# A Householder reflector step with its column scaled by 1/mu, pair instructions and a product on TensorE for wcol

### Which function is being tuned?

```python
def _L2_gnn_ref(features, A, W1, b1, W2, b2):
    deg = jnp.sum(A, axis=0) + jnp.sum(A, axis=1) - jnp.diagonal(A)
    d_inv_sqrt = jnp.where(deg > 0, jax.lax.rsqrt(deg), 0.0)
    L = jnp.diag(deg) - A
    L_norm = d_inv_sqrt[:, None] * L * d_inv_sqrt[None, :]
    _, U = jnp.linalg.eigh(L_norm)
    agg = jnp.einsum('mn,bnd->bmd', U.T, features)
    h = jax.nn.relu(agg @ W1 + b1)
    out = h @ W2 + b2
    return jnp.einsum('nm,bmd->bnd', U, out)
...
h = jnp.maximum(_layernorm(x, axis=-1), 0.0)
x = x + _L0_gnn_ref(h, adj, L0_gnn_W1, L0_gnn_b1, L0_gnn_g1, L0_gnn_be1, L0_gnn_W2, L0_gnn_b2, L0_gnn_g2, L0_gnn_be2)
```

### Which lines change?

The column's scale 1/mu times the mask (gm) takes the place of the products with 1/beta; u and A u are one pair instruction of two columns, and so are u/h and A u/h. The scalars of the correction of wx come from a product of wcol with the column on TensorE instead of from two more columns of the first product, and A is updated in one go before the next root is read. GpSimd makes two products a step instead of five. The filler products stand in five places of the step, with other counts.

```diff
-            FILL_X, GROWTH, FILL_Q, FILL_ROWS = 1792, 5, 512, 256
+            FILL_X, GROWTH, FILL_Q, FILL_ROWS, FILL_PART = 1280, 5, 256, 768, 256
...
             def update(n, middle):
-                rows = rows_of(n)
-                prow = rows[1][:, n:P]
+                along_u, along_au = (row[:, n:P] for row in rows_of(n))
                 v.wait_ge(prow_ready, n + 1)
-                nc.vector.scalar_tensor_tensor(dot[:, :], prow[:, 1:2], beta[:, :], s_[:, :], ALU.mult, ALU.add).then_inc(by_dve, 1)
                 link.sync()
-                nc.vector.scalar_tensor_tensor(A1[:, n:P], prow, utcol[:, :], A[:, n:P], ALU.mult, ALU.subtract).then_inc(half_ready, 1)
+                link.mark(nc.vector.scalar_tensor_tensor(dot[:, :], along_au[:, 1:2], beta[:, :], s_[:, :], ALU.mult, ALU.add))
+                nc.vector.scalar_tensor_tensor(A1[:, n:P], along_au, utcol, A[:, n:P], ALU.mult, ALU.subtract).then_inc(half_ready, 1)
                 middle()
-                v.wait_ge(by_pool, 4 * n + AU)
-                v.wait_ge(by_dve, dot_of(n))
-                link(nc.vector.scalar_tensor_tensor(wc0[:, :], utcol[:, :], dot[:, :], X3[:, n + 1, 3:4], ALU.mult, ALU.subtract))
-                link.mark(nc.vector.tensor_tensor(wcol[:, :], wc0[:, :], tau[:, n:n + 1], ALU.mult))
-
-            def update_rest(n):
-
-                nc.vector.scalar_tensor_tensor(A[:, n:P], rows_of(n)[0][:, n:P], wcol[:, :], A1[:, n:P], ALU.mult, ALU.subtract).then_inc(a_ready, 1)
+                link.sync()
+                link(nc.vector.tensor_tensor(rho[:, :], dot[:, :], tau[:, n:n + 1], ALU.mult))
+                nc.vector.scalar_tensor_tensor(wcol[:, :], utcol, rho[:, :], tau_au, ALU.mult, ALU.subtract).then_inc(wcol_ready, 1)
+                v.wait_ge(half_ready, n + 2)
+                v.wait_ge(wcol_ready, n + 2)
+                nc.vector.scalar_tensor_tensor(A[:, n:P], along_u, wcol[:, :], A1[:, n:P], ALU.mult, ALU.subtract).then_inc(a_ready, 1)
...
                 v.wait_ge(mu_ready, n + 1)
-                link.mark(nc.vector.reciprocal(rmu[:, :], mu[:, :]))
-                v.wait_ge(by_pool, 4 * n + RHO)
-                link.mark(nc.vector.scalar_tensor_tensor(took[:, :], rho[:, :], before_u, before_au, ALU.mult, ALU.subtract))
+                nc.vector.reciprocal(rmu[:, :], mu[:, :]).then_inc(rmu_ready, 1)
+                link.mark(nc.vector.tensor_scalar(sg[:, :], alpha, 0.0, -0.5, ALU.is_ge, ALU.add))
+                v.wait_ge(rmu_ready, n + 1)
+                link.mark(nc.vector.scalar_tensor_tensor(mu2[:, :], rmu[:, :], sigma, mu[:, :], ALU.mult, ALU.add))
+                link.sync(1)
+                link.mark(nc.vector.tensor_tensor(half_alpha[:, :], sg[:, :], alpha, ALU.mult))
                 v.wait_ge(wx_ready, n + 1)
-                link.mark(nc.vector.tensor_scalar(sg[:, :], alpha, 0.0, -0.5, ALU.is_ge, ALU.add))
-                link.sync(2)
-                link.mark(nc.vector.scalar_tensor_tensor(mu2[:, :], rmu[:, :], sigma, mu[:, :], ALU.mult, ALU.add))
-
-                link.sync(2)
-                nc.vector.scalar_tensor_tensor(wx[:, :], utcol[:, :], took[:, :], pC[:, 0:1], ALU.mult, ALU.subtract).then_inc(wx_kept, 1)
-                link.sync()
+                nc.vector.scalar_tensor_tensor(wx, X3[:, n, 2:3], from_wcol, from_half, ALU.mult, ALU.subtract).then_inc(wx_kept, 1)
+                link.sync(1)
                 link.mark(nc.vector.tensor_tensor(beta[:, :], mu2[:, :], sg[:, :], ALU.mult))
-                if n:
-                    link.sync(1)
-                    update_rest(n - 1)
-                link.sync()
-                nc.vector.reciprocal(rb[:, :], beta[:, :]).then_inc(by_dve, 1)
-
-
-                link.mark(nc.vector.scalar_tensor_tensor(h[:, :], beta[:, :], alpha, sigma, ALU.mult, ALU.add))
-                nc.vector.scalar_tensor_tensor(u, e1, beta[:, :], xm, ALU.mult, ALU.add).then_inc(u_ready, 1)
+                link.sync(1)
+                link.mark(nc.vector.scalar_tensor_tensor(h[:, :], mu2[:, :], half_alpha[:, :], sigma, ALU.mult, ALU.add))
+
+                v.wait_ge(wx_kept, n + 1)
+                v.wait_ge(a_ready, n + 1)
+                link.sync(1)
+                nc.vector.scalar_tensor_tensor(X3[:, n + 1, 2:4], IAQ[:, n + 1:n + 2 + P:P], beta[:, :], X3[:, n, 0:4:3], ALU.mult, ALU.add).then_inc(u_ready, 1)
                 link.sync()
                 link.mark(nc.vector.reciprocal(hinv, h[:, :]))
-                v.wait_ge(by_dve, rb_of(n))
-                link.mark(nc.vector.tensor_tensor(rbh[:, :], xl[:, :], rb[:, :], ALU.mult))
-
+                v.wait_ge(below_made, gm_of(n))
+                link.sync()
+                link.mark(nc.vector.scalar_tensor_tensor(xh[:, :], xm, hinv, gm[:, :], ALU.mult, ALU.mult))
                 v.wait_ge(along_ready, n + 1)
                 link.mark(nc.vector.scalar_tensor_tensor(s_[:, :], beta[:, :], along_1, along_x, ALU.mult, ALU.add))
+                v.wait_ge(u_ready, n + 1)
+                link.mark(nc.vector.tensor_tensor(scaled_[:, :], X3[:, n + 1, 2:4], hinv.broadcast_to([P, 2]), ALU.mult))
+                v.wait_ge(below_made, wxm_of(n))
                 link.sync(1)
-                link.mark(nc.vector.tensor_tensor(xh[:, :], rbh[:, :], hinv, ALU.mult))
-                v.wait_ge(by_pool, 4 * n + PART)
-                link.mark(nc.vector.tensor_tensor(utcol[:, :], u, hinv, ALU.mult))
-                link.sync(1)
-
                 nc.vector.scalar_tensor_tensor(X3[:, n + 1, 0:1], xh[:, :], s_[:, :], wxm[:, :], ALU.mult, ALU.subtract).then_inc(x_ready, 1)
...
-                masked = nc.gpsimd.tensor_tensor(xl[:, :], X3[:, n, 0:1], LT[:, n + 1:n + 2], ALU.mult)
...
+                pool.wait_ge(rmu_ready, n + 1)
+                nc.gpsimd.tensor_tensor(gm[:, :], rmu[:, :], LT[:, n + 1:n + 2], ALU.mult).then_inc(below_made, 1)
+                pool.wait_ge(below_made, gm_of(n))
                 pool.wait_ge(wx_kept, n + 1)
-                nc.gpsimd.tensor_tensor(wxl[:, :], wx[:, :], LT[:, n + 1:n + 2], ALU.mult).then_inc(by_pool, 1)
...
-                nc.gpsimd.tensor_scalar(wxm[:, :], wxl[:, :], rb[:, :], floor[:, n + 2:n + 3], ALU.mult, ALU.subtract).then_inc(by_pool, 1)
-                nc.gpsimd.tensor_scalar(X3[:, n + 1, 3:4], A[:, n + 1:n + 2], beta[:, :], wx[:, :], ALU.mult, ALU.add).then_inc(by_pool, 1)
+                nc.gpsimd.tensor_scalar(wxm[:, :], X3[:, n, 3:4], gm[:, :], floor[:, n + 2:n + 3], ALU.mult, ALU.subtract).then_inc(below_made, 1)
...
-                if n:
-                    t.wait_ge(by_pool, 4 * (n - 1) + AU)
                 t.wait_ge(x_ready, n + 1)
...
-                nc.tensor.matmul(pS[:, 0:4], xm.broadcast_to([P, P]), X3[:, n, :], start=True, stop=True).then_inc(sums_ready, 1)
+                nc.tensor.matmul(pS[:, 0:2], xm.broadcast_to([P, P]), X3[:, n, 0:2], start=True, stop=True).then_inc(sums_ready, 1)
+                keep_clock(nc, pQ, ident, FILL_PART)
                 t.wait_ge(half_ready, n + 1)
-                nc.tensor.matmul(pC[:, 0:1], A1[:, :], xm, start=True, stop=True).then_inc(wx_ready, 1)
+                nc.tensor.matmul(pC[:, 0:1], A1[:, :], xm, start=True, stop=True)
+                keep_clock(nc, pQ, ident, FILL_PART)
+                t.wait_ge(wcol_ready, n + 1)
+                nc.tensor.matmul(pC[:, 1:2], xm.broadcast_to([P, P]), wcol[:, :], start=True, stop=True).then_inc(wx_ready, 1)
```

More of the change, by code:

```diff
@@ L254, in eigenvectors @@
     floor = sb("floor", [P, P])
-    mu, rmu, mu2, sg, beta, rb, h, s_, dot, wc0, wcol, wx, xl, wxl, rbh, xh, wxm, rho, took, utcol = (
-        sb(n, [P, 1]) for n in ("mu", "rmu", "mu2", "sg", "beta", "rb", "h", "along", "dot", "wc0", "wcol", "wx", "xl", "wxl", "rbh", "xh", "wxm", "spread", "took", "utcol"))
+    mu, rmu, mu2, sg, half_alpha, beta, h, s_, dot, wcol, gm, xh, wxm, rho = (
+        sb(n, [P, 1]) for n in ("mu", "rmu", "mu2", "sg", "half_alpha", "beta", "h", "along", "dot", "wcol", "gm", "xh", "wxm", "rho"))
+    scaled_ = sb("scaled", [P, 2])
+    utcol, tau_au = scaled_[:, 0:1], scaled_[:, 1:2]
     A1 = sb("A1", [P, P])
@@ L269, in eigenvectors, with gm_of, wxm_of @@
     zeroed = sem("zeroed")
-    by_pool = sem("by_pool"); by_dve = sem("by_dve")
-    RHO, BELOW, PART, AU = range(1, 5)
-    def dot_of(n):
+    rmu_ready = sem("rmu_ready"); below_made = sem("below_made"); wcol_ready = sem("wcol_ready")
+    def gm_of(n):
+        return 2 * n + 1
+    def wxm_of(n):
         return 2 * n + 2
-    def rb_of(n):
-        return 2 * n + 1
     STORED = range(OWN_PAIRS * PAIR, STORED_PAIRS * PAIR)
@@ L325, in _ @@
             v.wait_ge(zeroed, 2)
-            link.mark(nc.vector.memset(rho[:, :], 0.0))
-            link.mark(nc.vector.memset(utcol[:, :], 0.0))
+            nc.vector.memset(wcol[:, :], 0.0).then_inc(wcol_ready, 1)
             link(nc.vector.tensor_scalar(floor[:, :], ident, FLOOR, None, ALU.mult))
@@ L361, in reflect @@
```

(27 more changed lines are left out.)

### What does the profiler show before the change?

The page is one execution under the profiler, slowest core; times in us unless marked ns, Lnnn a source line. Parts: engine busy times, 40 slices in busy tenths (PEclk is TensorE's granted clock), DMA queues, the critical chain, the costliest instruction groups (busy, mean ns, idle before and its releaser), DMA issues. The chain is left out here.

```text
span 762.1 us, 14593 instructions; the slowest of 8 cores (759.7 to 762.1 us)
## 1 busy us (share of the span) xinstructions
PE 627.6 (82%) x3745; PEld 469.4 (62%) x3745; DVE 609.5 (80%) x3681; ACT 490.3 (64%) x1553; POOL 245.8 (32%) x905
## 2 busy tenths in 40 slices
PE   5999999999999999999479798687392677679886
PEld 4676777777777788888344344332271564557886
DVE  5889899999999999999899899978655645347775
ACT  1135788888888888887458659768262135465663
POOL 3556565555555555555410000000210440000000
PEclk9899999999999999999979879869587788899997
DMA  2780000000000000000000000000300001110001
GB/s 75 204 226 1 2 2 2 2 2 2 1 3 2 3 2 2 2 1 2 2 0 1 1 1 1 0 1 1 111 1 7 2 0 29 28 56 0 1 1 56
DMA packets 11458, 15.90 MB, mean 21 GB/s; under 512 B 2349, under 2 KB 6254, under 8 KB 11118
## 3 DMA queue, kind: packets, MB, share of 16 engines
q1 hardware_dynamic: 11374, 14.95, 7.1%
HBM read 12.79 MB, written 2.16 MB: 20 GB/s over the span
## 5 line engine op out<-in xcount | busy, mean ns | idle before, releaser
L142 PE MATMUL eig_pQ<-IAQ 128*128 128x256 bf16 x731 | 126.9, 277 | 1.3 <-PEq L160 1.3
L719 PE MATMUL eig_pD<-big,L_W 128*128 128x256 f32 (+1 forms) x306 | 91.0, 379 | 0.0
L647 ACT ACTIVATE eig_mu<-eig_pS,tiny 128x1 f32<-128x1 f32 x126 | 32.9, 261 | 82.7 <-PE eig_pS L778 80.2
L142 PEld LDWEIGHTS eig_pQ<-IAQ 128*128 128x128 bf16 x731 | 76.1, 107 | 16.1 <-issue 1.5
L981 DVE SCALAR_TENSOR_TENSOR eig_prod<-eig_shifts,eig_d,eig_R 128x64 f32<-128x64 f32 x256 | 61.7, 282 | 0.3
L988 DVE SCALAR_TENSOR_TENSOR eig_R<-eig_R,eig_ne,eig_prod 128x64 f32<-128x64 f32 x256 | 61.1, 282 | 0.0
L778 PEld LDWEIGHTS eig_pS<-eig_X 128*128 128x128 f32 x252 | 38.2, 191 | 36.3 <-POOL eig_X L549 34.0
L795 PE MATMUL eig_pP<-IAQ,eig_X 128*128 128x256 f32 (+62 forms) x252 | 58.3, 313 | 1.1
L548 POOL TENSOR_SCALAR eig_wxm<-eig_wxl,eig_rb,eig_floor 128x1 f32<-128x1 f32 x126 | 47.0, 373 | 28.3 <-DVE eig_rb L393 25.7
L780 PE MATMUL eig_pC<-eig_X,eig_A 128*128 128x1 f32 x252 | 48.4, 262 | 7.7 <-DVE eig_A L350 4.2
L581 ACT ACTIVATE eig_hb<-x,eig_b_b,eig_b_r 128x128 f32<-128x128 f32 x128 | 52.4, 483 | 0.5 <-POOL eig_b_b L456 0.5
(11 more groups left out here) (565 smaller groups left out, 1938.0 us busy)
## 6 DMA issues: line engine op xcount, KB each, us to landing
x<-in_Wih SPq DMA_DIRECT2D x1, 1024.0 KB, 6.6
x<-in_Whh SPq DMA_DIRECT2D x1, 1024.0 KB, 8.1
rest<-x SPq DMA_DIRECT2D x16, 64.0 KB, 2.4
x<-rest SPq DMA_DIRECT2D x1, 1024.0 KB, 4.9
out<-x SPq DMA_DIRECT2D x4, 256.0 KB, 2.5
L_W<-in_L_W SPq DMA_DIRECT2D x2, 128.0 KB
srow_i<-in_srow_i SPq DMA_DIRECT2D x1, 128.0 KB
x<-in_x SPq DMA_DIRECT2D x8, 0.5 KB, 10.7
```

Source lines behind the costliest of these rows:

```text
L142: nc.tensor.matmul(bank[:, 0:FILL], bits[:, 0:P], bits[:, 0:FILL], start=True, stop=True)
L719: last = nc.tensor.matmul(pD[j][:, first * P:(first + count) * P], T["L0_W1"][:, j * P:(j + 1) * P], big[:, bass.ds(of_pair(k, l) + first ...
```

### How fast was the old version?

| | |
|---|---|
| time, median of 3 runs | 763.87 us (763.73 to 764.16) |
| profiled execution, its own time | 763.8 us |
| span of its slowest core | 762.1 us |
| spans of the 8 cores | 759.7 to 762.1 us |
| granted TensorE clock, mean of the slowest core | 0.909 |
| first and last root of the reduction (L647) | 14.7 and 364.8 us |
| busy over the span: PE, DVE, ACT, POOL | 82%, 80%, 64%, 32% |

### What did the forecast say?

The prediction took the closed reflector chain to bound the kernel, with ScalarE binding next. A net 0.2 us a step, counted half as 0.11 us, times 126 saved 14 us, giving 750 us, range 732 to 765.

### Did it help?

New time over old: 1.0335, so slower.

The changed kernel takes 789.42 us (788.65 to 790.08, 8 runs), against 763.8 us (763.14 to 764.65, 8 runs) before: a ratio of 1.0335, interval 1.0323 to 1.0346. It is 25.6 us slower.

A forecast was written before the change was run, and what follows sets the result against it.

The forecast's parts named there:

- The first step that failed: From wx to the next column, VectorE's stretch was put at 1.0 us, 0.2 to 0.25 us less than 1.22 us.
- products with 1/beta that were to go: Between wx and the next column, two VectorE products with 1/beta were to go, leaving 18 instructions a step instead of 20.
- The second step that failed: From column to wx: new TensorE pass runs beside the square root, so wx stays about 1.44 us after the column.
- ScalarE binds and cuts the gain in half: ScalarE's uneven idle, about 0.33 us a step, was to limit the 0.2 us net gain to 0.11 us a step.
- The strongest way to the other side: Filler and the new pass hold wx back 0.3 us each step, adding 0.08 us a step, 10 us: 774 us.
- The forecast that filler can win nothing: In the reflector chain, the granted clock is already 1.00, so filler products were said to win nothing.
- The remark that steps with two blocks behind the third product leave TensorE little room: On TensorE, which gets two more filler products a step, such steps already have little room; no separate size given.
- the forecast gain: Over the root-to-root chain, 0.11 us a step was to be saved, times 126 steps, 14 us.

### Why was the prediction wrong?

**The main cause** is that VectorE's instructions in the changed step wait on more than one semaphore. Five of its 18 instructions carry two or three waits, where one of 20 did before. With the same instructions in the same order and one wait each, the stretch from the first to the last root fell from 372.6 to 352.9 us, 19.7 of the 22.5 us that the change had added there, and the kernel took 769.4 us instead of 789.4 us. With three waits put back that had nothing to wait for, the stretch grew by 14.7 us and the kernel took 785.95 us. The price isn't a fixed one: six satisfied waits put into the kernel before lengthened its stretch by 4.7 us only.

**The first step that failed: from wx (the product of A with the column) to the next column VectorE spends 1.0 us, as it has two instructions less.** It measured 1.29 us in one step where it was 1.22 us, and 1.31 us in the mean where it was 1.20 us. The forecast counted instructions and put the waits between them at nothing. In the changed step x/h (xh in the code) starts 0.10 us behind the end of 1/h, the pair u and Au 0.21 us behind the start of h, and the column 0.19 us behind the start of the scaled pair. With one wait each, these three distances and that of A behind wcol shrink by 0.32 us a step together, and wx to the next column takes 1.02 us in a step where nothing comes late, 1.12 us in the mean. So the 1.0 us fits the instructions without their waits. One of the products with 1/beta that were to go is in the code the reciprocal itself; VectorE made a single product with it. And the two instructions saved didn't make VectorE less busy: 2.57 us a step instead of 2.49 us. The Trainium skill (Perfetto Trace Analysis, section "Identifying Dependency Chains") says that an instruction that waits on multiple engines may have EventSemaphore instructions, with the additional conditions, inserted ahead of it. Such instructions don't count as busy in the profile, so no row here shows whether that is what takes the time; A's two signals both come from VectorE, and it started 0.10 us behind wcol's end all the same.

**The second step that failed: wx comes about where it was, 1.44 us behind the column.** It came 1.60 us behind it in one step, and 1.57 us instead of 1.48 us in the mean. The new product on TensorE was no cause: it ended 0.29 us ahead of wx. The forecast took the update of A, 0.19 us, out of the stretch behind wx, and put it at nothing in its new place, ahead of the root's reciprocal 1/mu. There the time from wcol to 1/mu grew from 0.24 to 0.51 us (0.43 us with one wait each), and this ate up what wcol gained by coming 0.65 us behind the column instead of 0.84 us. With A alone moved back behind beta, its waits kept, wcol to 1/mu took 0.34 us, wx to the next column 1.42 us, and the stretch got 7.0 us shorter: the price of A moves with it.

**ScalarE binds and cuts the gain in half.** It didn't: its idle time ahead of the roots rose from 80.2 to 115.7 us, as the whole step got longer behind VectorE.

**The strongest way to the other side** was filler and the new pass holding back wx, at 774 us. The sign came true, the mechanism didn't: wx waited for neither, and the fillers of the kernel before, put into the changed one, gave 805.0 us. The forecast that filler can win nothing, as the clock is full already, missed too: at the same clock of 1.00 the old fillers made the stretch 8.8 us longer, as the rows product came later and dot with it. The remark that steps with two blocks behind the third product leave TensorE little room told only once the extra waits were gone: with one wait each, VectorE's dot stood 3.4 us in 150 us waiting for the rows product, and h 1.7 us for GpSimd's masked scale. In that kernel wx to the next column is 0.08 us shorter than before, column to wx 0.13 us longer, and the stretch of 352.9 us is still 2.8 us above the 350.1 us of before. So the forecast gain isn't there even without the extra waits.

**The granted clock** was 1.00, full speed, before and after from 100 to 365 us, so it has no part in the difference there.

### What carries over to other kernels?

In a chain of small dependent instructions, count the waits of each instruction, not only the instructions: two instructions saved were worth less than four places with a second or third wait cost, 0.32 us a step. Put signals that are awaited together on one semaphore, and hang a wait on an earlier instruction that has none, but see whether that one then has to stand: h did, for 1.7 us in 150 us. A rewrite that merges work into fewer instructions merges their dependences too, so price it by distances from start to start, not by busy time. And an instruction that is moved along the chain takes its price with it, as A's update did.

### What did the runs show of the hardware?

A satisfied wait on VectorE wasn't free. In the kernel with one wait for each instruction, one more put ahead of x/h, of the column and of A's update cost 14.7 us together over 126 steps, 0.117 us a step, and the distances grew back to those of the changed kernel or near them (0.186 to 0.258 us from 1/h to x/h, 0.117 to 0.184 us from the scaled pair to the column). Nor is the price fixed: in the kernel before, one such wait ahead of A and two ahead of u left the distance to the instruction in front unchanged (0.070 to 0.071 us, and 0.117 us). What the engine does in that time, and what sets where it is hidden, no run here shows. The Trainium skill (Perfetto Trace Analysis, section "DVE / Act Engine Instruction (TENSOR_ADD, Activation, etc)") puts the wait ahead of the span that the profiler reports of an instruction, and the traces agree: x/h has a mean length of 0.220 us with one wait and 0.221 us with two.
